# Phase sequences of a convolution kept in buffers of their own, its next pair brought forward by three steps, and sums of the setup moved from GpSimd to VectorE

## The diff under test

The nine phase sequences leave `conv_s`: sequence 0 is read in place from `y32`, and the others get buffers of their own or ones that are free at that time (`area_x`, `area_b`, `seq_late`). They are made at steps 2, 5 and 11 of the odd iteration in three parts, the rounding moves to step 17 and the split, in two parts, to steps 18 and 19. `HEAD` goes from 4 to 7. The two outputs of the second linear map (`tok_out`) are taken in two steps in place of one. The units of the second layer (`late`) in the normal iterations start in the projections and leave out other steps. In the setup, the sums of filter phases (`sum_phases`) are made by VectorE and not by GpSimd, with a third stage buffer for raw filters, and the sequences of the second pair are made at points 30 to 32.

```diff
-HEAD = 4
+HEAD = 7
...
-FULL = Order(lambda n: 1 + 4 * n // 3, 1, 2, [s for s in range(26) if s not in (3, 14)], 6, 9)
+FULL = Order(lambda n: 1 + 4 * n // 3, 1, 2, [-12, -10, -7, 1, 2, 3, 4, 5, 6, 7, 8, 9, 10, 11, 12, 13, 14, 16, 18, 20, 22, 23, 24, 25], 6, 9)
...
+PHASES_OF_NEXT = 30
 BANDS_AT = {first + n + LAG: (tb, n) for tb, first in MIX_FROM.items() for n in range(2 * TILES)}
 FIRST_OF = [next(n for n, w in enumerate(WORK) if w[0] * NPROD + w[1] == c) for c in range(CHUNKS)] + [len(WORK)]
 LAST_EVENT = max([p.group_at[(OC - 1, 4)] + 3 - HEAD - POINTS - STEP0 for p in (STEADY, SECOND)] + [TAIL_STEP])
 W2_STEP = LAST_EVENT + 1
-assert W2_STEP + 2 < STEPS - HEAD + 1
+
+PHASES_AT = [2, 5, 11]
+SPLIT_AT = [TAIL_STEP + 1, TAIL_STEP + 2]
+assert SPLIT_AT[-1] < STEPS - HEAD and W2_STEP < STEPS - HEAD
...
-        seq = conv_s[:, 0:NSEQ * 2 * ML].rearrange("p (n b m) -> p n b m", n=NSEQ, b=2)
...
+
+        area_x = sb("area_x", [C, 2 * TOK])
+        xTs = [area_x[:, 0:TOK]] + [sb(f"xT{g}", [C, TOK]) for g in (1, 2)]
+        x_hl = area_x[:, TOK:].bitcast(F16).rearrange("p (x n) -> p x n", x=2)
+
+        seq_late = sb("seq_late", [C, NSEQ - 3, 2, ML])
+        y_phases = y32[:, :, :].rearrange("c b (m r) -> c r b m", r=PH)
+        seq_of = [(slice(0, 1), y_phases[:, 3:4, :, 0:ML]),
+                  (slice(1, 3), area_x[:, 0:4 * ML].rearrange("p (n b m) -> p n b m", n=2, b=2)),
+                  (slice(3, 5), seq_late[:, 0:2]), (slice(5, 9), seq_late[:, 2:6])]
+
+        dif = area_b[:, 0:4 * (ML + 1)].rearrange("p (n b m) -> p n b m", n=2, b=2)
+
         mx_hl = sb("mx_hl", [C, 2, TOK], F16)
         qv = sb("qv", [128, H0 * TOK + J * H0 * DH])
         Q = qv[:, 0:H0 * TOK].rearrange("p (h t) -> p h t", h=H0)
         V = qv[0:A, H0 * TOK:].rearrange("p (j n) -> p j n", j=J)
-        w_stage = qv[:, 0:H0 * DH + LAYER_W]
...
+        w_stage = area_h[:, 0:H0 * DH + LAYER_W]
         RAW = PH * KT * 128
-        stage = [qv[:, 0:RAW], area_h[:, 0:RAW]]
+
+        stage = [qv[:, 0:RAW], area_h[:, 0:RAW], w_hl[:, :, :].rearrange("p x n -> p (x n)").bitcast(F32)[:, 0:RAW]]
         phases = [s.rearrange("p (k r n) -> p k r n", k=KT, r=PH) for s in stage]
+        STAGE_OF = [0, 1, 2, 0]
...
-
             def load_raw(o):
-                if o >= 2:
-                    pool.wait_ge(s_lo, NPROD * (o - 1))
-                pool.dma_start(stage[o % 2][:, 0:TAPS * 128], dram["wc"][o]).then_inc(s_stage[o % 2], 16)
-
-            def sum_phases(o):
-
-                raw = phases[o % 2]
-                pool.wait_ge(s_stage[o % 2], 16 * (o // 2 + 1))
-                if o >= 1:
-                    pool.wait_ge(s_lo, NPROD * (o - 1) + 5)
-                else:
-                    pool.wait_ge(s_pad, 2)
-                pool.tensor_tensor(f_ab.rearrange("p k (r n) -> p k r n", r=2), raw[:, :, 0:2, :], raw[:, :, 2:4, :],
-                                   ALU.add).then_inc(s_sum, 1)
-                pool.wait_ge(s_sum, 3 * o + 1)
-                pool.tensor_tensor(f_p, f_ab[:, :, 0:128], f_ab[:, :, 128:256], ALU.add).then_inc(s_sum, 1)
-                pool.tensor_tensor(f_cd.rearrange("p k (r n) -> p k r n", r=2), raw[:, :, 0::2, :], raw[:, :, 1::2, :],
-                                   ALU.add).then_inc(s_sum, 1)
+                pool.dma_start(stage[STAGE_OF[o]][:, 0:TAPS * 128], dram["wc"][o]).then_inc(s_stage[STAGE_OF[o]], 16)
...
-            sum_phases(0)
+            pool.wait_ge(taps_ready.h, taps_ready.at(1, 1))
             load_raw(1)
-            for o in range(1, OC):
-                sum_phases(o)
-                if o + 1 < OC:
-                    load_raw(o + 1)
-            pool.wait_ge(s_lo, NPROD * 3)
+            pool.wait_ge(y_split.h, y_split.at(0, 1))
+            load_raw(2)
+            pool.wait_ge(s_lo, NPROD)
+            load_raw(OC - 1)
+
+            pool.wait_ge(s_lo, NPROD * 2)
...
+                if ro.l is not None:
+                    power(ro.l, 1, 1)
...
-                if ro.l is not None:
-                    power(ro.l, 1, 1)
                 if isinstance(ro.b, int) and ro.b == 2:
                     zero_sums()
+                if ro.l is not None:
+                    power(ro.l, 2, 1)
                 if ro.send is not None:
                     scatter(ro.send, SENDS // 2, SENDS // 2)
-                if ro.l is not None:
-                    power(ro.l, 2, 1)
...
+                if n == 0 and not (isinstance(tb, int) and tb < 2):
+                    act.wait_ge(y_split.h, y_split.at(back(pair_of(tb), 1), 1))
...
-                    if n == 1 and not (isinstance(tb, int) and tb < 2):
-                        act.wait_ge(seq_ready.h, seq_ready.at(back(pair_of(tb), 1), 1))
...
             def seq_round(k):
                 act.wait_ge(seq_ready.h, seq_ready.at(k, 1))
-                act.activation(seq_hi[:, :, :, :], seq, ACT.Copy).then_inc(seq_hi_ready.h, 1)
+                if not (isinstance(k, int) and k == 0):
+                    act.wait_ge(conv_done.h, conv_done.at(back(k, 1), CHUNKS))
+                for n, src in seq_of:
+                    ins = act.activation(seq_hi[:, n], src, ACT.Copy)
+                ins.then_inc(seq_hi_ready.h, 1)
...
                     if ro.tl is not None and s == 2:
                         tok_exp(ro.tl)
                     conv_at(ro, STEP0 + s)
-                    if ro.parity == 1 and ro.next_pair is not None and s == W2_STEP + 1:
+                    if ro.parity == 1 and ro.next_pair is not None and s == TAIL_STEP:
                         seq_round(ro.next_pair)
...
-            def phases_of_y(k):
-
-                phase.start(k)
-                first = 2 * k if isinstance(k, int) else Index(k.reg, 2 * k.off, 2)
-                for r in range(2):
-                    dve.wait_ge(y_ready.h, y_ready.at(back(first, -r), TILES))
-                yv = y32[:, :, :].rearrange("c b (m r) -> c r b m", r=PH)
-                now, later = yv[:, :, :, 0:ML], yv[:, :, :, 1:ML + 1]
-                y3 = now[:, 3:4]
+            def phases_of_y(k, part):
+
+                now, later = y_phases[:, :, :, 0:ML], y_phases[:, :, :, 1:ML + 1]
                 two = lambda x: x.to_broadcast((C, 2, 2, ML))
-                dve.tensor_tensor(seq[:, 1:3], now[:, 1:3], two(y3), ALU.subtract)
-                dve.tensor_tensor(seq[:, 3:5], later[:, 0:2], two(y3), ALU.subtract)
-                if not (isinstance(k, int) and k == 0):
-                    dve.wait_ge(selu_ready.h, selu_ready.at(back(k, 1), OC))
-                dve.tensor_tensor(dif, yv[:, 0:3:2, :, 0:ML + 1], yv[:, 1:2, :, 0:ML + 1].to_broadcast((C, 2, 2, ML + 1)),
-                                  ALU.subtract)
-                phase.link(dve.tensor_copy(seq[:, 0:1], y3))
-                for n in range(2):
-                    for d in range(2):
-                        ins = dve.tensor_tensor(seq[:, 5 + 2 * n + d], dif[:, n, :, d:d + ML], seq[:, 2 + n], ALU.subtract)
-                ins.then_inc(seq_ready.h, 1)
-
-            def phases_split(k):
-                dve.wait_ge(seq_hi_ready.h, seq_hi_ready.at(k, 1))
-                dve.tensor_tensor(seq_lo[:, :, :, :], seq, seq_hi[:, :, :, :], ALU.subtract).then_inc(y_split.h, 1)
+                if part == 0:
+                    phase.start(k)
+                    first = 2 * k if isinstance(k, int) else Index(k.reg, 2 * k.off, 2)
+                    for r in range(2):
+                        dve.wait_ge(y_ready.h, y_ready.at(back(first, -r), TILES))
+                    dve.tensor_tensor(seq_of[1][1], now[:, 1:3], two(now[:, 3:4]), ALU.subtract)
+                    dve.tensor_tensor(seq_of[2][1], later[:, 0:2], two(now[:, 3:4]), ALU.subtract)
+                elif part == 1:
+                    phase.link(dve.tensor_tensor(dif, y_phases[:, 0:3:2, :, 0:ML + 1],
+                                                 y_phases[:, 1:2, :, 0:ML + 1].to_broadcast((C, 2, 2, ML + 1)), ALU.subtract))
+                else:
+                    for n in range(2):
+                        less = (seq_of[1][1][:, 1], seq_of[2][1][:, 0])[n]
+                        for d in range(2):
+                            ins = dve.tensor_tensor(seq_late[:, 2 + 2 * n + d], dif[:, n, :, d:d + ML], less, ALU.subtract)
+                    ins.then_inc(seq_ready.h, 1)
+
+            def phases_split(k, part):
+
+                if part == 0:
+                    dve.wait_ge(seq_hi_ready.h, seq_hi_ready.at(k, 1))
+                for n, src in seq_of[0:3] if part == 0 else seq_of[3:]:
+                    ins = dve.tensor_tensor(seq_lo[:, n], src, seq_hi[:, n], ALU.subtract)
+                if part == 1:
+                    ins.then_inc(y_split.h, 1)
             def conv_event(k, name, o):
...
                 elif unit == 10:
                     dve.wait_ge(h3_ready.h, h3_ready.at(b, 1))
                     norm_sums(h3[:, :], 1, link)
-                elif unit == 11:
                     norm_var(1, link)
                 elif unit == 12:
...
```

(81 more changed lines are left out.)

## The computation

```python
logits = (x @ Wl.T + bl).reshape(Bq, Tq, H, K)              # K = 31 taps, H = 4 heads
logits = jnp.where(valid[None, :, None, :], logits, -jnp.inf)
w = jax.nn.softmax(logits, axis=-1)
xg = x.reshape(Bq, Tq, H, d)[:, jnp.clip(pos, 0, Tq - 1)]
y = jnp.einsum('bthk,btkhd->bthd', w, xg).reshape(Bq, Tq, Cq)
y = y.transpose(0, 2, 1) + bias[None, :, None]
z = jax.lax.conv_general_dilated(y, Wc, (1,), 'VALID', dimension_numbers=('NCH', 'OIH', 'NCH'))
z = jax.nn.selu((z + bc[None, :, None]).transpose(0, 2, 1))
h = z @ W2.T + b2
...
h = h + _L0_attn_ref(_layernorm(h, axis=-1), ...)   # 8 heads of 64, softmax, position scores
h = h + _L0_ffn_ref(_layernorm(h, axis=-1), ...)    # 8 experts of 256, top 2, and a shared one
h = h + _L1_attn_ref(_layernorm(h, axis=-1), ...)   # linear attention without softmax
h = h + _L1_ffn_ref(_layernorm(h, axis=-1), ...)    # 64 experts of 64, top 8 of 4 groups, capacity 256
```

## The kernel as it stood

| | |
|---|---|
| time, median of 3 runs | 2361.46 us (2357.06 to 2362.17) |
| profiled execution, its own time | 2359.19 us |
| its span | 2357.4 us |
| PE busy | 1982.3 us (84%) |
| VectorE (DVE) busy | 1474.1 us (63%) |
| ScalarE (ACT) busy | 856.1 us (36%) |
| GpSimd (POOL) busy | 809.3 us (34%) |
| mean granted clock of TensorE | 0.931 of full speed |

### Profiler output for the unedited kernel

The page is one execution under the profiler, slowest core; times in us unless marked ns, Lnnn a source line. Parts: engine busy times, 40 slices in busy tenths (PEclk is TensorE's granted clock), DMA queues, the critical chain, the costliest instruction groups (busy, mean ns, idle before and its releaser), DMA issues. The chain is left out here.

```text
span 2357.4 us, 46690 instructions
## 1 busy us (share of the span) xinstructions
PE 1982.3 (84%) x16960; PEld 1589.8 (67%) x16960; DVE 1474.1 (63%) x4358; ACT 856.1 (36%) x2169; POOL 809.3 (34%) x641
## 2 busy tenths in 40 slices
PE   3578999999999999999999999999988887356660
PEld 2576887888788778778887778787866565234440
DVE  4785365676767676767676766676666757434440
ACT  2344443434343434443444443434334342011110
POOL 3340000014142323223231415050505234768885
PEclk9989999999999999999999999999999998677775
DMA  6574753434243323433342324132300001047665
GB/s 202 196 269 148 261 176 132 163 114 131 80 133 119 120 76 117 123 99 94 99 126 78 107 84 136 46 107 82 97 1 10 7 3 22 10 92 130 114 95 71
DMA packets 167588, 251.52 MB, mean 107 GB/s; under 512 B 67379, under 2 KB 123011, under 8 KB 166608
## 3 DMA queue, kind: packets, MB, share of 16 engines
q10 hardware_dynamic: 43672, 153.59, 19.7%
q0 software_dynamic: 56688, 51.20, 10.2%
q1 hardware_dynamic: 67016, 43.91, 7.2%
HBM read 203.09 MB, written 87.40 MB: 123 GB/s over the span
## 5 line engine op out<-in xcount | busy, mean ns | idle before, releaser
L995 PE MATMUL Cb<-seq_hi,ring 128*128 128x174 f16 x4544 | 597.2, 241 | 31.1 <-DVE seq_lo L1663 20.8
L995 PE MATMUL Cb<-seq_lo,ring 128*128 128x174 f16 x2272 | 529.7, 240 | 0.0
L911 POOL DMA_INDIRECT slots_dram<-rows,slot_i x384 | 460.6, 1199 | 119.9 <-issue 117.9
L995 PEld LDWEIGHTS Cb<-seq_hi,ring 128*128 128x128 f16 x4544 | 405.8, 98 | 58.8 <-DVE seq_lo L1663 21.3
L899 POOL TENSOR_TENSOR rstd<-ve,minus_half 115x3 f32<-115x3 f32 x64 | 65.3, 1020 | 1103.9 <-DVE ve L1727 634.8
L1487 ACT ACTIVATE area_h<-W,nmax 115x345 f32<-115x345 f32 x384 | 209.7, 546 | 628.6 <-DVE nmax L1979 574.0
L995 PE MATMUL W<-area_k,qv 128*115 128x345 f32 (+1 forms) x1536 | 427.8, 473 | 11.3 <-DVE h L1914 8.3
L1979 DVE TENSOR_REDUCE nmax<-W 115x1 f32<-115x345 f32 x384 | 196.5, 512 | 246.2 <-PE W L995 198.7
L1168 PEld LDWEIGHTS W<-ident,area_h 115*115 115x115 f32 x1152 | 166.5, 183 | 108.0 <-ACT area_h L1487 56.3
L995 PEld LDWEIGHTS Cb<-seq_lo,ring 128*128 128x128 f16 x2272 | 222.3, 98 | 17.7 <-issue 2.5
L995 PE MATMUL W<-w2eT,area_h 128*115 128x128 f32 x1536 | 198.5, 280 | 38.2 <-ACT area_h L1487 26.5
(11 more groups left out here) (233 smaller groups left out, 2938.3 us busy)
## 6 DMA issues: line engine op xcount, KB each, us to landing
ring<-filters_dram ACTq DMA_DIRECT2D x252, 512.0 KB
filters_dram<-ring ACTq DMA_DIRECT2D x36, 512.0 KB, 4.4
slots_dram<-in_empty_slots POOLq DMA_DIRECT2D x8, 1544.0 KB, 13.8
area_k<-slots_dram SPq DMA_DIRECT2D x64, 193.0 KB
band<-band_dram SPq DMA_DIRECT2D x64, 189.0 KB, 3.8
slots_dram<-rows,slot_i POOLq DMA_INDIRECT x384
x_win<-in_xpad SPq DMA_DIRECT2D x16, 252.0 KB
qv<-in_wc POOLq DMA_DIRECT2D x2, 1984.0 KB, 10.8
```

Source lines behind the costliest of these rows:

```text
L911: pool.indirect_dma_start(out=slots_d, out_offset=bass.IndirectOffsetOnAxis(ap=slot_i[parity(b)][:, m:m + 1], axis=0), in_=rows[parity(b)] ...
L995: return pe.matmul(o, l, r, start=start, stop=stop)
```

## Expected

The prediction took TensorE to set the pace in the iterations, so only the gap between pairs could be won there. Joints 21 us, setup 14 and second layer 1 summed to 36 us, giving 2325 us, range 2298 to 2358.

## Measured

The kernel now needs 2.5% less time.

The changed kernel took 2300.6 us (median of 8 runs, 2299.99 to 2306.39) against 2361.14 us before: a ratio of 0.9746, with a 95% interval of 0.9731 to 0.9761, or 60.5 us less. The profiled execution after took 2301.27 us with a span of 2299.4 us.

The account below looks back on a forecast made before the run.

Parts of the forecast that it names:

- the spread second layer: At the end, where no convolution fills TensorE, spreading the second layer was to add perhaps 1 us of gain.
- The row: End of an odd iteration: PE busy 7.11 of 10 us, VectorE 8.99, read as the gap where the sequences are made.
- The joints between the pairs: In the iterations, a shorter gap between pairs was to win 3.5 of 6.5 us at six joints, 21 us.
- The setup: In the setup, a shorter chain from sums to splits and early second-pair sequences were to gain PE 14 us.
- VectorE's sums would be about even: Setup: VectorE gets about 24 us of sums, loses 14 us of slow splits and what other slow operations lose.
- The way to a slower time: Setup sums on VectorE cost 24 us, its other work no faster, joints give 8: about 2377 us; slower had chance 0.10.

## Looking back

### Why the prediction was right in its range and wrong in its parts

The forecast was 2325 us, 36 us faster; measured are 60.5 us. The direction held, and the time lies inside the range of 2298 to 2358 us, near its fast end. That it does is in part luck: the largest term of the outcome had been given 1 us.

**The main cause of the outcome is the one that was given 1 us.** The new steps of the second layer's 24 units, with GpSimd's powers ahead of its scatters and the second norm's variance in the unit of its sums, are worth 31 us when they alone are put into the kernel before (2330.4 us), and 47 us when they alone are taken out of the changed kernel (2348.0 us). The step of the prediction that failed is "the spread second layer adds perhaps 1 us at the end, where no convolution fills TensorE". In effect it took the second layer for work that hides behind the matmuls as long as there is a convolution. Undone one after the other from the changed kernel, the 47 us are GpSimd's order and the variance 4.7, the first three units 6.9, units 3 to 14 some 10.3, units 15 and 16 20.7, and units 17 to 19 4.8.

An odd iteration has two dips of TensorE near its end, before at 1050 to 1060 us and at 1070 to 1080 us of the traced one. The timeline of VectorE in the first shows that the second layer does not hide. Before, at step 17 of an odd iteration (start, duration, instruction):

```profile
1050.42 0.52 DVE L1979 TENSOR_REDUCE nmax<-W 115x1 f32<-115x345 f32 x1 [2.66 <-issue]
1050.85 0.25 DVE L1812 TENSOR_SCALAR sc<-sc 115x192 f32<-115x192 f32 x1
1051.13 1.35 DVE L1813 RECIPROCAL sc<-sc 115x192 f32<-115x192 f32 x1
1052.52 0.36 DVE L1814 TENSOR_TENSOR ss<-sc,gate_b 115x192 f32<-115x192 f32 x1
1052.91 0.87 DVE L1914 SCALAR_TENSOR_TENSOR h<-W,comb,h 115x128 f32<-115x128 f32 x3
1053.82 0.78 DVE L1693 TENSOR_TENSOR conv_s<-Cb,conv_s 128x348 f32<-128x348 f32 x1
1054.45 0.50 DVE L1898 SCALAR_TENSOR_TENSOR area_h<-area_h,W 128x345 f32<-128x345 f32 x1
1054.87 0.50 DVE L1979 TENSOR_REDUCE nmax<-W 115x1 f32<-115x345 f32 x1
```

VectorE takes its work in order. Between one row maximum (`nmax`, which the softmax of the attention needs) and the next lie unit 15 of the second layer (the gate's scores, three lines, 2.0 us), an expert's sum, a result of the convolution and a hidden layer: 4.45 us from start to start. TensorE waits first for the expert's sum, then for ScalarE's exponential, which waits for the row maximum:

```profile
1053.84 0.84 PE L995 MATMUL W<-area_k,qv 128*115 128x345 f32 x2 [1.03 <-DVE h L1914]
...
1056.17 0.56 PE L1168 MATMUL W<-ident,area_h 115*115 115x115 f32 x3 [1.50 <-ACT area_h L1487]
```

After the change unit 15 sits four steps earlier, in a step that is lighter and has other matmuls to run meanwhile:

```profile
1006.90 0.52 DVE L1986 TENSOR_REDUCE nmax<-W 115x1 f32<-115x345 f32 x1 [0.18 <-PE W L997]
1007.33 0.25 DVE L1819 TENSOR_SCALAR sc<-sc 115x192 f32<-115x192 f32 x1
1007.62 1.35 DVE L1820 RECIPROCAL sc<-sc 115x192 f32<-115x192 f32 x1
1009.00 0.36 DVE L1821 TENSOR_TENSOR ss<-sc,gate_b 115x192 f32<-115x192 f32 x1
1009.40 0.52 DVE L1905 SCALAR_TENSOR_TENSOR area_h<-area_h,W 128x345 f32<-128x345 f32 x1
1010.98 0.52 DVE L1986 TENSOR_REDUCE nmax<-W 115x1 f32<-115x345 f32 x1 [1.06 <-PE W L997]
```

From one row maximum to the next it is still 4.08 us, but here it is VectorE that waits 1.06 us for TensorE, which is busy throughout, so the 2 us cost nothing. That it is these units was measured: with units 15 to 19 put back to their old steps the changed kernel took 2326.2 us, with only 17 to 19 put back 2305.4 us. Units 15 and 16 are thus worth about 21 us, 17 to 19 some 5 us. In the profiled executions 14.1 us of the difference between these two runs lie in batches 2 to 11 and 6.5 in batches 14 and 15; how the units cost time in the last two batches wasn't traced.

The first dip is still there after the change (PE busy 7.74 us of 10), for another reason. ScalarE rounds the sequences from 1021.46 to 1023.54 us, the exponential of a row maximum that was ready at about 1022.6 stands behind it, and PE waits for that:

```profile
1024.12 0.56 PE L1170 MATMUL W<-ident,area_h 115*115 115x115 f32 x3 [1.54 <-ACT area_h L1491]
```

**The row was read right and given to the wrong work.** The prediction took the stretch from 1050 to 1060 us (PE busy 7.11 of 10, VectorE 8.99) as the place where the sequences are made. The timeline has them from 1064.18 to 1068.0 us, in the next ten microseconds, where PE was busy 9.88 us:

```profile
1064.18 0.85 DVE L1649 TENSOR_TENSOR conv_s<-y 128x376 f32<-128x376 f32 x1
...
1066.82 1.15 DVE L1658 TENSOR_TENSOR conv_s<-conv_s 128x188 f32<-128x188 f32 x4
```

TensorE was then busy with 48 matmuls of the second linear map, so making the sequences cost nothing. Their rounding and split do lie in the second dip, from 1069.98 and from 1075.35 us, but PE's waits there (0.36 and 2.00 us) are over by 1073.50 us, and ScalarE was free again 1.11 us before its exponential could start. Moving the sequences gave nothing by itself: batches 2 to 11 take 1127.6 us with the early sequences and 1127.8 us without, both with the new second layer and the old head start of four steps (the pair's convolution begins that many steps before the end of the iteration ahead of it). What it gave is the room for the longer head start.

**The joints between the pairs, given 21 us, gave about 8.** With the head start put back from seven steps to four the changed kernel took 2308.7 us, 8 us more. The mechanism was right, filling the gap with the next pair's matmuls: the stretch without a matmul of the convolution is 31.1 us long before, 28.3 with a head start of four steps and 19.6 with seven. The size was wrong, 1.5 us per joint and not 3.5, and two thirds of it came by another way than the idle time: of the 7.4 us in batches 2 to 11, 2.3 are idle time of PE and 5.1 are busy time for the same matmuls. The longest wait of the second dip is 2.00 us before, 1.54 with four steps and 1.15 with seven (before, then after):

```profile
1073.50 1.84 PE L995 MATMUL W<-w2eT,area_h 128*115 128x128 f32 x12 [2.00 <-ACT area_h L1487]
```

```profile
1041.21 1.54 PE L997 MATMUL W<-w2eT,area_h 128*115 128x128 f32 x12 [1.15 <-ACT area_h L1491]
```

From 2.00 to 1.54 it is the outputs of the second linear map in two steps, which halve what VectorE does ahead of the row maximum (1.01 to 0.55 us); that is read from the timeline, no run tests it alone. The total for the batches with a convolution came out near the forecast (26 us against 21), but mostly through the second layer. And the head start needs the new second layer, which gained 16.6 us in these ten batches without it: with the early sequences and seven steps but the old steps of the second layer, batches 2 to 11 took 1150.6 us, 6 us more than before the change. Its units then meet the rounding and splitting of the sequences at steps 17 to 19 as well; that this is the reason is read from the order of the steps and wasn't measured apart.

**The setup, given 14 us, gave 19.4.** That VectorE's sums would be about even was right: its busy time fell by 17 us over the whole execution although it took them over. With only the sums back on GpSimd (and so the loads behind them), the setup was 12.9 us longer and the splits of one buffer took 3906 ns on average in place of 1225. The remaining 6.5 us come from the order of the loads or the early sequences of the second pair; that was not taken apart. The Trainium skill, in "SBUF — State Buffer", sections "Who interferes with whom" and "Summary: rules for kernel authors", says that a VectorE instruction with two SBUF inputs contends with a GpSimd instruction that reads SBUF, and that the one issued second blocks until the first has ended. The trace before agrees: on one buffer the split, which reads two, took 1224 ns in the median and 5425 ns at most; the 4.2 us between them fit one of GpSimd's sums (means of 4260 to 5283 ns), and each of the five slow splits before (3375 to 5514 ns) overlaps such a sum. The cost can fall on the other side: three splits inside one sum of 1024 columns took 1207 to 1218 ns, and that sum 7684. VectorE's reductions, with one input, took 1036 ns on average both with and without GpSimd's sums; the three of them that ran beside a sum took 1030, 1033 and 1056 ns.

**The last two batches gave 11 us.** Their 203.8 us became 192.8. With the steps alone put back they took 197.5 us, with GpSimd's order and the merged variance put back too 204.4 us. Both halves count: the spread over the steps 4.7 us, and the powers ahead of the scatters with the merged variance 6.9 us. Between these two runs VectorE's wait for GpSimd's power goes from 0.2 to 6.3 us, which fits most of the 6.9 us; the two weren't tried apart.

**The way to a slower time** (sums on VectorE costing 24 us in the setup) did not come about: VectorE's own work got faster in exchange, as the rows had suggested, and its busy time as a whole fell.

### What to carry to other kernels

Where an engine takes its work in order and feeds a chain of short steps, look in the timeline at what stands between one of its chain instructions and the next, and at who waits there, not at its busy share: VectorE was 63% busy before and after, yet moving 4 us of work by four steps was worth some 21 us. Before a dip of TensorE is given to the work that a change moves, the timeline of that stretch says which instructions are in it; here a row ten microseconds away would have corrected the forecast. Parts of a change that load the same steps aren't additive: the second layer's part was worth 31 us without the rest and 47 us with it.

### What the runs showed of the hardware

An elementwise VectorE instruction with two inputs in SBUF can lose a whole GpSimd instruction's time: the same split of 128x1024 took 1207 ns at the least and 5514 ns at the most in the setup before, and 1214 to 1240 ns in all 36 cases once GpSimd made no sums. GpSimd's sums of 1024 columns took 2931 to 7684 ns before; VectorE needs 1221 ns for the same.

A short dip also costs through the clock. In the stretch from 1070 to 1080 us before, the granted clock was 0.83, a mean of the two levels of 2.4 and 1.2 GHz, after two waits of PE in the 20 us ahead (1.03 and 1.50 us) and with one of 2.00 us in it. The 12 matmuls right behind that wait took 1.84 us, and the same 12 1.54 us after the change. Each of the five pairs of batches 2 to 11 before has one wait of 2.00 us, and each time the clock fell between 0.2 us ahead of its end and 1.2 us behind it; once it also fell beside the waits of 1.03 and 1.50 us. With the head start of four steps that wait was 1.54 us and the clock fell in three of the five pairs; with seven steps it was 1.15 us and the clock fell in none. In the pair's 224.3 us after, PE was busy 218.87 us for the work that took 221.01 us before, and over the five pairs 1093.7 us for 1107.0.
